# A gated recurrence: one 16-column product for both state parts of the candidate

**Profile.** How to read it: one execution, slowest core, us unless ns; L and a number is a source line. 1 busy time by engine, 2 the same in 40 slices (tenths; PEclk the granted TensorE clock), 3 DMA queues, 4 the chain that set the end, 5 groups by cost and what they waited for, 6 DMA issues and landing times.

```text
span 942.5 us, 55544 instructions
## 1 busy us (share of the span) xinstructions
PE 827.8 (88%) x22854; PEld 746.9 (79%) x22854; DVE 456.7 (48%) x2207; ACT 397.4 (42%) x2185; POOL 234.4 (25%) x1046
## 2 busy tenths in 40 slices
PE   3889889888898888898888888888988888888887
PEld 3888788888888788888888888888888888888886
DVE  5444444444444444444444444444444444444444
ACT  3444444444444444444444444444444444444443
POOL 3222222222222222222222222222222222222222
PEclk9555555555555555555555555555555555555555
DMA  2000000000000000000000000000000000000000
GB/s 87 4 11 11 11 11 3 8 11 11 11 11 0 11 11 11 11 6 6 11 11 11 11 0 11 11 11 11 6 5 11 11 11 11 0 11 11 11 6 6
DMA packets 10233, 10.29 MB, mean 11 GB/s; under 512 B 1264, under 2 KB 9712, under 8 KB 10224
## 3 DMA queue, kind: packets, MB, share of 16 engines
q1 hardware_dynamic: 9936, 10.10, 3.3%
q10 hardware_dynamic: 288, 0.07, 0.0%
HBM read 5.97 MB, written 4.19 MB: 11 GB/s over the span
## 4 chain that ended last, share of the span: by engine, by line
PE 62%; DVE 15%; ACT 14%; issue 8%; DMA 1%; SPq 0%; POOL 0%; ACTq 0%; POOLq 0%; DVEq 0%
PE bank_r L481 26%; PE bank_c L481 18%; PE bank_z L481 17%; DVE highs L385 15%; ACT bank_mix L298 10%; ACT bank_mix L291 4%; DMA wi<-w_input 1%; DVE wi L369 0%; DVE tops L326 0%; PE bank_c L439 0%; PE bank_z L439 0%; PE bank_r L439 0%; SPq L185 0%; ACT wi L270 0%; SPq L176 0%
## 5 line engine op out<-in xcount | busy, mean ns | idle before, releaser
L481 PEld LDWEIGHTS bank_r<-highs,ws 128*128 128x128 f16 x4096 | 149.2, 106 | 176.6 <-DVE highs L385 176.6
L481 PE MATMUL bank_r<-highs,ws 128*128 128x8 f16 x4096 | 192.6, 171 | 96.2 <-DVE highs L385 90.0
L380 DVE TENSOR_TENSOR_SCAN bank_memory<-bank_c,reset_rows 128x32 f32<-128x32 f32 x512 | 118.5, 232 | 306.2 <-ACT reset_rows L287 306.2
L242 POOL TENSOR_TENSOR unscaled<-carry,shrink 128x16 f32<-128x16 f32 x512 | 113.4, 221 | 598.1 <-DVE carry L387 598.1
L481 PE MATMUL bank_c<-highs,ws 128*128 128x8 f16 x4096 | 260.1, 174 | 0.0
L481 PE MATMUL bank_z<-highs,ws 128*128 128x8 f16 x4096 | 253.9, 168 | 0.0
L302 ACT ACTIVATE carry<-carry 128x16 f32<-128x16 f32 x512 | 115.9, 226 | 241.2 <-DVE carry L387 241.2
L385 DVE TENSOR_TENSOR_SCAN highs<-bank_mix,carry 128x48 f16<-128x48 f32 x512 | 131.6, 257 | 152.3 <-ACT bank_mix L298 152.3
L481 PEld LDWEIGHTS bank_z<-highs,ws 128*128 128x128 f16 x4096 | 188.4, 104 | 0.0
L481 PEld LDWEIGHTS bank_c<-highs,ws 128*128 128x128 f16 x4096 | 188.4, 104 | 0.0
L287 ACT ACTIVATE reset_rows<-bank_r 128x16 f32<-128x16 f32 x512 | 95.0, 186 | 165.6 <-PE bank_r L481 162.1
(11 more groups left out here) (69 smaller groups left out, 726.8 us busy)
## 6 DMA issues: line engine op xcount, KB each, us to landing
X<-x SPq DMA_DIRECT2D x33, 128.0 KB, 2.0
y<-X SPq DMA_DIRECT2D x32, 128.0 KB, 1.7
ws<-w_state SPq DMA_DIRECT2D x2, 384.0 KB, 3.7
wi<-w_input SPq DMA_DIRECT2D x2, 384.0 KB, 5.8
bias<-bias ACTq DMA_DIRECT2D x1, 64.0 KB, 4.2
h_sb<-h ACTq DMA_DIRECT2D x1, 8.0 KB, 3.5
```

The lines of the kernel that those rows point to most:

```text
L242: nc.gpsimd.tensor_tensor(unscaled[:, new, :], state(new), state_shrink.broadcast_to([P, G]), ALU.mult).then_inc(unscaled_ready, 1)
L380: nc.vector.tensor_tensor_scan(memory, hidden_row(par, sg), reset_row(par, sg), 0.0, ALU.mult, ALU.add).then_inc(memory_ready, 1)
L481: last = nc.tensor.matmul(step_sums(gate, par, sg, o), weights(ws, part, kc, gate, o), half_columns(half, q, kc), start=False, stop=True, ...
```

**Starting point.**

- median of 3 runs: 944.02 us (943.91 to 944.21)
- profiled execution: 944.26 us, span 942.5 us
- granted TensorE clock, us 100 to 900: 0.50 of full speed
- busy, us 100 to 900 of the span: TensorE products 716.68, weight loads 646.60, VectorE 387.19, ScalarE 340.75, GpSimd 197.63 us
- chain that ended last, by engine: PE 62%, DVE 15%, ACT 14%, issue 8%, DMA 1%
- TensorE idle before a step's first product: 78.0 us in 390 times (us 100 to 900)
- one step: the high scan's starts are at 500.38 and 502.18 us
- in that step: first product 500.69, update sigmoid 501.85 us

**Reference program.**

```python
def step(h, x_t):                       # 512 steps; x_t, h: (8, 256)
    fused = sigmoid(concatenate([x_t, h], axis=-1) @ w_W + w_b)
    hidden_state, output_state = split(fused, 2, axis=-1)
    memory_state = x_t @ wx_W + wx_b + hidden_state * (h @ wh_W + wh_b)
    h_new = output_state * h + (1.0 - output_state) * tanh(memory_state)
    return (h_new, h_new)
_, hs = lax.scan(step, h0, xT)
return x + swapaxes(hs, 0, 1)
```

**Modification.** The state weights' high part is multiplied once with a tile `pairs` that holds both state parts side by side (16 columns), in place of two products of 8 columns. The two results lie in neighbouring PSUM columns, and the memory state becomes a scan over 48 elements, three to each output, with 0, 1 and the reset gate as factors. A copy of the high part into `pairs` is new on VectorE. The candidate's input part is copied into the same PSUM rows. The Z products that need only the high part go behind the C products. A step has 32 state products.

```diff
@@ -65,11 +66,11 @@
 
         h0_sb = sb("h0_sb", [P, G], fp32)
 
+
         carry = sb("carry", [P, 2, MIX * G], fp32)
         highs = sb("highs", [P, 2, MIX * G], fp16)
-        lows = sb("lows", [P, 2, G], fp16)
-
-        reset_rows = sb("reset_rows", [P, 2, GROUP * 2 * G], fp32)
+        pairs = sb("pairs", [P, 2, HALVES, G], fp16)
+        reset_row = sb("reset_row", [P, MEMORY * G], fp32)
         unscaled = sb("unscaled", [P, 2, G], fp32)
         warm = sb("warm", [P, 1], fp32)
 
...
@@ -93,7 +94,7 @@
         bank_z = [pb(f"bank_z{i}") for i in range(2)]
         bank_c = [pb(f"bank_c{i}") for i in range(2)]
         bank_memory = pb("bank_memory")
-        memory = bank_memory[:, 0:2 * G]
+        memory = bank_memory[:, 0:MEMORY * G]
         mix_row = pb("bank_mix")[:, 0:MIX * G]
 
         state_weights_in = [sem(f"state_weights_in{k}") for k in range(KC)]
...
@@ -146,7 +148,7 @@
             return highs[:, q, MIX - 1::MIX]
 
         def low(q):
-            return lows[:, q, :]
+            return pairs[:, q, 1, :]
 
         def upper(words):
             return words.bitcast(bf16)[:, 1::2]
...
@@ -159,13 +161,12 @@
             nc_engine.tensor_tensor(xsplit[:, g, 2, :], xsplit[:, g, 1, :], upper(xsplit[:, g, 1, :]),
                                     ALU.subtract).then_inc(input_split[g], 1)
 
-        HIDDENS = GROUP * 2 * G
-
-        def hidden_row(par, sg):
-            return bank_c[par][:, sg * 2 * G:(sg + 1) * 2 * G]
-
-        def reset_row(par, sg):
-            return reset_rows[:, par, sg * 2 * G:(sg + 1) * 2 * G]
+
+
+        HIDDENS = GROUP * MEMORY * G
+
+        def memory_sums(par, sg):
+            return bank_c[par][:, sg * MEMORY * G:(sg + 1) * MEMORY * G]
 
         def gate_sums(bank, sg):
             return bank[:, sg * G:(sg + 1) * G]
...
@@ -258,7 +259,7 @@
                                      ACT.Copy, scale=state_unit).then_inc(input_copied[g], 1)
 
             def copy_candidate(par):
-                nc.scalar.activation(reset_rows[:, par, 1::2], bank_c[par][:, HIDDENS:HIDDENS + GROUP * G], ACT.Copy
+                nc.scalar.activation(bank_c[par][:, 2:HIDDENS:MEMORY], bank_c[par][:, HIDDENS:HIDDENS + GROUP * G], ACT.Copy
                                      ).then_inc(candidate_copied, 1)
 
 
...
@@ -274,7 +275,7 @@
             to_minus_one = act.alloc_register("to_minus_one")
             act.reg_load(to_one, back[0:1, 0:1].bitcast(int32))
             act.reg_load(to_minus_one, back[0:1, 1:2].bitcast(int32))
-            act.wait_ge(rows_filled, 1)
+            act.wait_ge(rows_filled, 3)
             act.wait_ge(candidate_summed, 1)
             copy_candidate(0)
 
...
@@ -284,7 +285,7 @@
                     new = 1 - q
 
                     act.wait_ge(reset_summed, n * BLOCK + (s + 1))
-                    nc.scalar.activation(reset_row(par, sg)[:, 0::2], gate_sums(bank_r[par], sg), ACT.Sigmoid, scale=to_one
+                    nc.scalar.activation(reset_row[:, 2::MEMORY], gate_sums(bank_r[par], sg), ACT.Sigmoid, scale=to_one
                                          ).then_inc(memory_operands, 1)
 
                     act.wait_ge(update_summed, n * BLOCK + (s + 1))
...
@@ -295,7 +296,7 @@
 
                         act.wait_ge(y_ready, n * BLOCK + s)
                     act.wait_ge(memory_ready, n * BLOCK + (s + 1))
-                    nc.scalar.activation(mix_row[:, 1::MIX], memory[:, 1::2], ACT.Tanh, scale=to_one
+                    nc.scalar.activation(mix_row[:, 1::MIX], memory[:, 2::MEMORY], ACT.Tanh, scale=to_one
                                          ).then_inc(candidate_ready, 1)
 
                     act.wait_ge(carry_ready, n * BLOCK + (s + 2))
...
@@ -314,8 +315,8 @@
         @block.vector
         def _(dve):
             nc.vector.memset(mix_row, 0.0).then_inc(rows_filled, 1)
-            for bank in bank_c:
-                nc.vector.memset(bank[:, 0:HIDDENS], 0.0).then_inc(rows_filled, 1)
+            nc.vector.memset(reset_row[:, 0::MEMORY], 0.0).then_inc(rows_filled, 1)
+            nc.vector.memset(reset_row[:, 1::MEMORY], 1.0).then_inc(rows_filled, 1)
 
             dve.wait_ge(h0_in, 16)
             nc.vector.tensor_reduce(tops[:, TOPS - 1:TOPS], h0_sb[:, :], AX.X, ALU.max, apply_absolute_value=True
...
@@ -361,6 +362,7 @@
                                     ).then_inc(pick_scaled, 1)
             dve.wait_ge(high_ready, 1)
             nc.vector.tensor_tensor(low(0), state(0), high(0), ALU.subtract).then_inc(low_ready, 1)
+            nc.vector.tensor_copy(pairs[:, 0, 0, :], high(0)).then_inc(pair_ready, 1)
 
             split_input(dve, nc.vector, 0)
             for k, (half, fp) in enumerate(((wi, wi32), (ws, ws32))):
...
@@ -375,9 +377,8 @@
                     two_a_step = dve.snap(t * 2 + 2 * (s + 1))
 
 
-
                     dve.wait_ge(memory_operands, two_a_step)
-                    nc.vector.tensor_tensor_scan(memory, hidden_row(par, sg), reset_row(par, sg), 0.0,
+                    nc.vector.tensor_tensor_scan(memory, reset_row[:, :], memory_sums(par, sg), 0.0,
                                                  ALU.mult, ALU.add).then_inc(memory_ready, 1)
 
 
...
@@ -389,6 +390,7 @@
 
                     dve.wait_ge(carry_ready, t + (s + 2))
                     nc.vector.tensor_tensor(low(new), state(new), high(new), ALU.subtract).then_inc(low_ready, 1)
+                    nc.vector.tensor_copy(pairs[:, new, 0, :], high(new)).then_inc(pair_ready, 1)
 
                     if sg == 1:
                         nc.vector.tensor_tensor(xsplit[:, par, 1, :], xsplit[:, par, 0, :],
...
@@ -411,14 +413,16 @@
                 return words.bitcast(bf16)[:, :, 1::2]
 
             def step_sums(gate, par, sg, o):
-                if gate == C:
-                    return hidden_row(par, sg).rearrange("p (o b k) -> p o k b", o=KC, k=2)[:, o, 1, :]
                 return gate_sums((bank_r, bank_z)[gate][par], sg)[:, o * B:(o + 1) * B]
+
+            def hidden_sums(par, sg, o, halves):
+                v = memory_sums(par, sg).rearrange("p (o b k) -> p o k b", o=KC, k=MEMORY)
+                return v[:, o, 0:halves, :]
 
             def group_sums(bias_of, par, o):
                 if bias_of == HIDDEN:
-                    v = bank_c[par][:, 0:HIDDENS].rearrange("p (t o b k) -> p t o b k", o=KC, b=B, k=2)
-                    return v[:, :, o, :, 1]
+                    v = bank_c[par][:, 0:HIDDENS].rearrange("p (t o b k) -> p t o b k", o=KC, b=B, k=MEMORY)
+                    return v[:, :, o, :, 0]
                 bank, start = (bank_c[par], HIDDENS) if bias_of == CANDIDATE else ((bank_r, bank_z)[bias_of][par], 0)
                 return bank[:, start:start + GROUP * G].rearrange("p (t o b) -> p t o b", o=KC, b=B)[:, :, o, :]
 
...
@@ -454,7 +458,6 @@
 
             pe.wait_ge(consts_ready, CONSTS)
             pe.wait_ge(pick_scaled, 1)
-            pe.wait_ge(rows_filled, 3)
             issue_all(bias_products(0, (HIDDEN, CANDIDATE, R, Z)))
             pe.wait_ge(input_split[0], 1)
             pe.wait_ge(low_weights, KC)
...
@@ -483,15 +486,26 @@
                                                         skip_group_check=True)
                         return last
 
+                    def hidden_products(part, halves):
+
+                        for o in range(KC):
+                            for kc in range(KC):
+                                columns = slice(kc * B, (kc + 1) * B)
+                                moving = pairs[:, q, :, columns] if halves == 2 else high(q)[:, columns]
+                                to = hidden_sums(par, sg, o, halves) if halves == 2 else hidden_sums(par, sg, o, 1)[:, 0, :]
+                                last = nc.tensor.matmul(to, weights(ws, part, kc, C, o), moving, start=False, stop=True,
+                                                        skip_group_check=True)
+                        return last
+
                     pe.wait_ge(high_ready, t + (s + 1))
                     state_products(R, 1, high)
                     state_products(R, 0, high)
-                    state_products(C, 1, high)
-                    state_products(Z, 1, high)
+                    hidden_products(1, 1)
                     pe.wait_ge(low_ready, t + (s + 1))
                     state_products(R, 0, low).then_inc(reset_summed, 1)
-                    state_products(C, 0, high)
-                    state_products(C, 0, low).then_inc(memory_operands, 1)
+                    pe.wait_ge(pair_ready, t + (s + 1))
+                    hidden_products(0, 2).then_inc(memory_operands, 1)
+                    state_products(Z, 1, high)
                     state_products(Z, 0, high)
                     state_products(Z, 0, low).then_inc(update_summed, 1)
 
```

More of the change, by code:

```diff
@@ L38, in gated_recurrence @@
     MIX = 3
+    MEMORY = 3
     EXPONENT = 0x7F800000
@@ L123, in gated_recurrence @@
         low_ready = sem("low_ready")
+        pair_ready = sem("pair_ready")
         reset_summed = sem("reset_summed")
```

**Effect.** Run time went down by 2.2%.

The changed kernel takes 923.62 us (median of 4 runs, 922.78 to 923.98) against 944.08 us (943.91 to 944.21): ratio 0.9781, 95% interval 0.9767 to 0.9795. The profiled execution took 923.56 us, with a span of 921.4 us. TensorE's granted clock is 0.50 of full speed in the steady part before, the lower of its two levels (1.2 GHz), and the page after shows the same level from the second slice on; it plays no part in the difference.

The account below looks back on a forecast made before the run. Each of 512 steps was taken as a closed chain of about 1.80 us through scan, TensorE's products, update gate and tanh; 0.105 - 0.03 = 0.075 us a step, 38 us of 944, gives 906 us, range 893 to 926.

Parts of the forecast that it names:

- the slow end: Range end of 926 us: with VectorE's new copy in no overlap and slow, the gain shrinks towards 0.03 us a step.
- the memory scan does not take over: Before the tanh: scan ready at 501.82, while the tanh, behind the update sigmoid, starts at 501.905 instead of 501.98.
- the 0.105 us of four products: TensorE, each step: four products removed bring the last update product and ScalarE's two activations 0.105 us earlier, 54 us in all.
- the wait for the low part: TensorE before the low block: reached at about 501.01, but the low part arrives at 501.04, a loss of 0.03 us.
- The copy, forecast to arrive without a further loss: VectorE behind the low subtraction: copy at 500.90 to 501.08, arriving 501.13, ahead of the low block's issue end at 501.145.
- The strongest way to the slower side: Copy shares VectorE's time or GpSimd's port, TensorE stands still 0.2 us: 0.1 us a step lost, about 985 us; slower: 0.05.

**Why the prediction was right in direction and off in size.**

The forecast was 906 us, range 893 to 926, faster. Measured: 923.6 us, faster; the forecast gain of 0.075 us a step came out as 0.040. That 923.6 lies inside the range is luck: the slow end stood for a copy that comes late, and the copy came on time.

- The main cause of the measured gain. In 15 of 16 steps the tanh follows this path, in the kernel before and in the one after: the reset gate's four products with the low part (the reset block), the reset sigmoid, the memory scan. The change shortens it by 0.07 us, since 12 products and not 16 stand ahead of the reset block (reset sigmoid at 0.66 us of the step, not 0.73), and lengthens it by 0.03 us, since the scan has 48 elements and not 32 (261 ns, not 232). The difference, 0.04 us in 512 steps, is the 20.5 us. Two runs show it: with the four update products put back ahead of the wait, and all else of the change kept, the kernel took 960.75 us, 16.6 us more than before the change; with the changed kernel's scan cut to 32 elements it took 908.45 us, 15.2 us less than the changed kernel.
- The step that failed: "the memory scan does not take over", with the tanh taken to follow the update sigmoid at a fixed distance. The forecast had the scan ready at 501.82 and the tanh free to start at 501.905. The scan's end was forecast well (1.14 us of the step is 501.83 in the step of the kernel before whose first product is at 500.69), but the tanh comes 0.10 us behind it, which gives 501.93: in 15 of 16 steps ScalarE has a second wait ahead of the tanh, for GpSimd's result of the step before. So what counted was the 0.07 us by which the reset block came earlier, less the 0.03 us of the longer scan, and not the 0.105 us of four products less the 0.03 us of the wait for the low part. The rows of the kernel before had it to be read: its scan ended at 501.87 and its tanh started at 501.98, 0.13 us behind the update sigmoid, while in the first of 16 steps, without the second wait, the two activations stood 0.08 us apart. So 0.13 us was not a distance that the update sigmoid sets.
- The wait for the low part, forecast at 0.03 us: right. The first weight load of the reset block is at 0.35 us of the step, 0.07 us sooner than before, where four products are 0.105 us.
- The copy, forecast to arrive without a further loss: right for the time, not in the detail. In the step whose first product is at 500.42 it ran from 500.64 to 500.84 beside GpSimd's product and took 200 ns, the reset block took 0.12 us rather than 0.105 from its first load to the next group's, and the update sigmoid gained 0.06 us, not the forecast 0.075. That path had 0.06 us of slack (1.10 + 0.08 against a tanh at 1.24), so it cost nothing. Without the copy in the loop the kernel took 929.95 us, no faster.
- The four products fewer. On the path that binds they stand for nothing by themselves: they were taken from behind the reset block. What they do is make room for the move of four update products from ahead of the reset block to behind it. With that move alone, 36 products kept, the kernel took 939.13 us: the reset sigmoid started at 0.67 us, but the update sigmoid at 1.20 us then held the tanh, 0.08 us behind it. The whole change is thus a move that is worth 37 us where the update path allows it (960.75 to 923.62), paid for with 16.6 us for the layout that allows it (960.75 against 944.11 with the order of before).
- The strongest way to the slower side, a copy that makes TensorE stand still for 0.2 us, did not happen: the copy ended at 500.84 and the paired product's load started at 500.89. The forecast priced it at 0.1 us a step and 985 us; 0.1 us a step is 995 us. The range was also about 3 us narrower at each end than the gains named with it, 0.105 and 0.03 us a step, which give 890 and 929 us.

**What to carry to other kernels.**

Where two paths join at one instruction, work out both limits, each from the end of its last producer plus the distance that the rows of before show between them, and forecast the later one. A chain of waits names a single path. Where the other path's limit lies close to it (here 0.04 us apart before the change and 0.06 after), the chain may name the wrong one, and moving work from one path to the other tells which. Merging short products pays only if the saved time or the freed place lies ahead of what the binding path reads; count what the merged layout adds to the consumer too, here 16 scan elements at 2 ns each.

**What the hardware showed that was not expected.**

- A wait that had long been met still cost the activation behind it about 0.05 to 0.06 us: the tanh came 0.10 us after the scan with it and 0.04 us in the step without it, and the update sigmoid came 0.06 us later (1.16 us of the step, not 1.10) when the wait was put ahead of it.
- A 128x16 copy in fp16 took 200 ns on VectorE, longer than the 175 ns of the subtraction of the same size with an fp32 and an fp16 input, and a product of 16 columns took 191 ns where one of 8 took 174, but four of them still followed each other in 0.11 us, as four of 8 columns do.
- Taking that copy out of the loop made the kernel 6.3 us slower, more than half of it outside the span. No run here explains it.
